# Weaving addresses and small matmuls between large matmuls, one register load per step, and two steps prepared in the preceding pass

## What was changed

It has three parts. First, the registers of a whole step (20 of them) come by one load, ahead of the last tile of the preceding step, from a table `spots` that is laid out by steps. Second, the addresses of the next tile are computed in pieces, one or two behind each large matmul, and each of the first four large matmuls is followed by one small matmul; the tile's last instruction is now the fifth large matmul. Third, the index rows, one-hot matrices, source matrices and factors of steps 0 and 1 are loaded and made at the end of the preceding pass, and for the first pass in a phase of its own ahead of the loop.

```diff
-        tile_info = sb("tile_info", [1, TILES, INFO], I16)
+        spots = sb("spots", [1, STEPS1, SPOTS], I16)
...
+            def loads_before(k):
+                return k // 3 + (0 if k % 3 < AHEAD else 1)
...
+            with phase("index_in0", "index_in1", "source_in0", "source_in1", "factor_in0", "factor_in1", "hot_ready") as (
+                    block, index_in0, index_in1, source_in0, source_in1, factor_in0, factor_in1, hot_ready):
+                @block.sync
+                def _(sp):
+                    for k in range(AHEAD):
+                        load_index(sp, k, (index_in0, index_in1))
+                    for k in range(AHEAD):
+                        load_source(sp, k, (source_in0, source_in1))
+                        load_factor(sp, k, (factor_in0, factor_in1))
+                    for sem, count in ((index_in0, 16), (index_in1, 16), (source_in0, 16), (source_in1, 16), (factor_in0, 32), (factor_in1, 32)):
+                        sp.wait_ge(sem, count)
+
+                @block.vector
+                def _(dve):
+                    for k in range(AHEAD):
+                        dve.wait_ge((index_in0, index_in1)[k], 16)
+                        for b in range(DST_BLOCKS):
+                            make_hot(k, b, hot_ready)
+
             with nc.Fori(0, 10):
...
-                        for k in range(2):
-                            load_index(k)
-                            load_source(k)
-                            load_factor(k)
                         for k in range(STEPS1 + 2):
                             if k + 2 < STEPS1:
-                                sp.wait_ge(hot_ready, (k + 1) * DST_BLOCKS)
-                                load_index(k + 2)
+                                if k >= AHEAD:
+                                    sp.wait_ge(hot_ready, (k + 1 - AHEAD) * DST_BLOCKS)
+                                load_index(sp, k + 2, index_in)
                                 if k:
...
+                        sp.wait_ge(hot_ready, (STEPS1 - AHEAD) * DST_BLOCKS)
+                        for k in range(AHEAD):
+                            load_index(sp, k, index_in)
                         pass_landed(LAST1)
+                        sp.wait_ge(chunk_done, STEPS1)
+                        sp.wait_ge(best_ready, STEPS1)
+                        for k in range(AHEAD):
+                            load_source(sp, k, source_in)
+                            load_factor(sp, k, factor_in)
+                        for i in range(AHEAD):
+                            sp.wait_ge(index_in[i], 16 * (STEPS1 // 2))
+                            sp.wait_ge(source_in[i], 16 * len(range(i, STEPS1, 3)))
+                            sp.wait_ge(factor_in[i], 32 * len(range(i, STEPS1, 3)))
...
-                        def find_blocks(n):
-
-                            k, q = divmod(n, QUADS)
-                            spots = [pe.alloc_register(f"spot{n}_{j}") for j in range(1 + SUBS)]
-                            pe.load(spots, tile_info[0:1, q * STEPS1 + k, 0:1 + SUBS])
-                            at = [pe.snap(r, donate=True, min_val=0, max_val=(HI - (1 if j else DST_BLOCKS)) * P) for j, r in enumerate(spots)]
-                            blocks = ([table[:, b * P:][:, bass.ds(at[0], P)] for b in range(DST_BLOCKS)]
-                                      + [table[:, bass.ds(a, P)] for a in at[1:]])
-                            for block in blocks:
-                                pe.lower_ap(block, for_matmul_weights=True)
-                            return blocks
-
-                        def gather(k, q, blocks):
+                        def load_spots(k):
+
+                            found = [pe.alloc_register(f"spot{k}_{j}") for j in range(QUADS * (1 + SUBS))]
+                            pe.load(found, spots[0:1, k, 0:QUADS * (1 + SUBS)])
+                            return [pe.snap(r, donate=True, min_val=0, max_val=(HI - (1 if j % (1 + SUBS) else DST_BLOCKS)) * P)
+                                    for j, r in enumerate(found)]
+
+                        def blocks_of(found, q):
+                            first, *sources = found[q * (1 + SUBS):(q + 1) * (1 + SUBS)]
+                            return ([table[:, b * P:][:, bass.ds(first, P)] for b in range(DST_BLOCKS)],
+                                    [table[:, bass.ds(a, P)] for a in sources])
+
+                        def find(blocks, b):
+                            for of in blocks:
+                                for block in of[b:b + 1]:
+                                    pe.lower_ap(block, for_matmul_weights=True)
+
+                        def gather(k, q, blocks, ahead):
                             n = k * QUADS + q
                             if n >= 3:
                                 pe.wait_ge(tile_moved, n - 2)
                             for b in range(DST_BLOCKS):
-                                if not q:
-                                    pe.wait_ge(hot_ready, k * DST_BLOCKS + b + 1)
-                                nc.tensor.matmul(acc[n % 3][:, 0:TILE], blocks[b],
-                                                 hot[k % 2][b][:, q * TILE:(q + 1) * TILE], start=(b == 0), stop=(b == DST_BLOCKS - 1))
-                            ahead = find_blocks(n + 1) if n + 1 < TILES else None
-                            if not q:
-                                pe.wait_ge(source_in[k % 3], 16 * (k // 3 + 1))
-                            for j in range(SUBS):
-                                at = q * TILE + j * P
-                                last = nc.tensor.matmul(acc[n % 3][:, TILE + j * P:TILE + (j + 1) * P],
-                                                        blocks[DST_BLOCKS + j],
-                                                        source[k % 3][:, at:at + P], start=True, stop=True)
+                                if not q and k >= AHEAD:
+                                    pe.wait_ge(hot_ready, (k - AHEAD) * DST_BLOCKS + b + 1)
+                                last = nc.tensor.matmul(acc[n % 3][:, 0:TILE], blocks[0][b], hot[k % 2][b][:, q * TILE:(q + 1) * TILE],
+                                                        start=(b == 0), stop=(b == DST_BLOCKS - 1))
+                                if ahead:
+                                    find(ahead, b)
+                                if b < SUBS:
+                                    if not q and not b and k >= AHEAD:
+                                        pe.wait_ge(source_in[k % 3], 16 * loads_before(k))
+                                    at = q * TILE + b * P
+                                    nc.tensor.matmul(acc[n % 3][:, TILE + b * P:TILE + (b + 1) * P], blocks[1][b], source[k % 3][:, at:at + P],
+                                                     start=True, stop=True)
                             last.then_inc(tile_done, 1)
-                            return ahead
 
...
-                        blocks = find_blocks(0)
+                        found = load_spots(0)
+                        blocks = blocks_of(found, 0)
+                        for b in range(DST_BLOCKS):
+                            find(blocks, b)
                         for k in range(STEPS1):
                             for q in range(QUADS):
-                                blocks = gather(k, q, blocks)
+                                if q == QUADS - 1 and k < LAST1:
+                                    found = load_spots(k + 1)
+                                ahead = blocks_of(found, (q + 1) % QUADS) if q < QUADS - 1 or k < LAST1 else None
+                                gather(k, q, blocks, ahead)
+                                blocks = ahead
                                 if q == 1 and k:
                                     sum_up(k - 1)
                             nc.tensor.drain().then_inc(chunk_done, 1)
...
+                        for k in range(AHEAD):
+                            dve.wait_ge(index_in[k], 16 * (STEPS1 // 2))
+                            dve.wait_ge(chunk_done, STEPS1 - AHEAD + k + 1)
+                            for b in range(DST_BLOCKS):
+                                make_hot(k, b, hot_ready)
```

More of the change, by code:

```diff
@@ L72 @@
 TABLE_BLOCKS = HI
-INFO = 8
+SPOTS = 24
 assert HI % DST_BLOCKS == 0 and E + BUCKETS * (P - 1) + DST_GROUPS * (TILE - P) <= SLOTS
@@ L758, in slots_by_group @@
                         link(V.scalar_tensor_tensor(sub_key[:, :], sub_group[:, :], -float(HI), sub_key[:, :], ALU.mult, ALU.add))
-                        of_tile = lambda of, j: of[:, :].rearrange("o (t j) -> o t j", j=SUBS)[:, :, j]
-                        link(V.memset(tile_info[:, :, :], 0))
-                        link(V.tensor_scalar(tile_info[:, :, 0], of_tile(sub_group, 0), float(DST_BLOCKS * P), None, ALU.mult))
+                        link(V.memset(spots[:, :, :], 0))
+                        spot_of = spots[:, :, 0:QUADS * (1 + SUBS)].rearrange("o k (q f) -> o q k f", q=QUADS)
```

(38 more changed lines are left out.)

## What the kernel has to compute

```python
def _L1_gnn_ref(signal, weights, edge_src, edge_dst, itr):      # itr = 10
    sqrt_w = jnp.sqrt(weights)[:, None]
    def step(f, _):
        up = jnp.maximum(f[edge_dst] - f[edge_src], 0.0) * sqrt_w
        inf_norm = jax.ops.segment_max(up, edge_src, num_segments=n)
        inf_norm = jnp.maximum(inf_norm, 0.0)
        return (f + inf_norm, None)
    out, _ = jax.lax.scan(step, signal, None, length=itr)
    return out
```

## The kernel as it stood

| | us |
|---|---|
| median of 3 runs (lowest, highest) | 12982.82 (12968.39, 13039.59) |
| the profiled execution, its span | 12994.92, 12993.2 |
| TensorE matmul busy in the span | 7602.8 (59%) |
| VectorE busy | 7261.9 (56%) |
| GpSimd busy | 5878.7 (45%) |
| ScalarE busy | 4537.5 (35%) |

### Profiler output for the unedited kernel

The page is one execution under the profiler, slowest core; times in us unless marked ns, Lnnn a source line. Parts: engine busy times, 40 slices in busy tenths (PEclk is TensorE's granted clock), DMA queues, the critical chain, the costliest instruction groups (busy, mean ns, idle before and its releaser), DMA issues. The chain is left out here.

```text
span 12993.2 us, 136529 instructions
## 1 busy us (share of the span) xinstructions
PE 7602.8 (59%) x43174; PEld 3601.6 (28%) x43174; DVE 7261.9 (56%) x9827; ACT 4537.5 (35%) x4359; POOL 5878.7 (45%) x5357
## 2 busy tenths in 40 slices
PE   0200047658247667676676766767675876735555
PEld 0200024324113223232232322323343433422222
DVE  7843265436246666666666666666664655643333
ACT  0000014325124444443344434444453544522333
POOL 0877537677302212122221222212476776765553
PEclk9999988779579999999999999999887987867777
DMA  0100001001276556565565655656211111110010
GB/s 20 53 1 7 1 12 29 23 18 33 79 236 184 174 168 193 165 195 166 165 193 166 190 163 171 187 168 192 79 47 40 46 44 41 46 32 19 21 24 22
DMA packets 910664, 1238.93 MB, mean 95 GB/s; under 512 B 185107, under 2 KB 647123, under 8 KB 909883
## 3 DMA queue, kind: packets, MB, share of 16 engines
q1 hardware_dynamic: 739034, 1167.97, 27.0%
q0 software_dynamic: 170848, 61.17, 4.8%
HBM read 955.93 MB, written 272.71 MB: 95 GB/s over the span
## 5 line engine op out<-in xcount | busy, mean ns | idle before, releaser
L1442 ACT ACTIVATE parts_out<-acc 96x1024 bf16<-96x1024 f32 x2320 | 2363.6, 1021 | 3326.0 <-PE acc L1406 3143.1
L1399 PE MATMUL acc<-dst_hot,parts 128*128 128x512 bf16 x11600 | 2964.3, 386 | 885.3 <-DVE dst_hot L1456 662.9
L1372 POOL DMA_INDIRECT group_best<-best_dram,best_row x1250 | 1254.3, 1003 | 4462.6 <-SPq L1339 4134.9
L909 POOL DMA_INDIRECT gathered<-table_dram,gather_index x2219 | 2497.6, 1126 | 1479.6 <-issue 720.8
L933 DVE TENSOR_SCALAR hot_space<-index_rows,node_f 128x2048 bf16<-128x2048 int16 (+1 forms) x2420 | 1683.2, 743 | 1072.8 <-remote 660.9
L1456 DVE TENSOR_SCALAR dst_hot<-dst_rows,node_f 128x2048 bf16<-128x2048 int16 x2900 | 2043.8, 741 | 255.2 <-DMA dst_rows<-slot_dst_dram 173.9
L1008 PE MATMUL bank<-hot_space,parts 128*96 128x512 bf16 x5676 | 1430.5, 408 | 533.0 <-DVE hot_space L933 334.2
L1399 PEld LDWEIGHTS acc<-dst_hot,parts 128*128 x11600 | 1012.4, 99 | 2080.7 <-DVE dst_hot L1456 659.6
L1406 PE MATMUL acc<-source,parts 128*128 128x128 bf16 x9280 | 927.4, 223 | 905.7 <-issue 899.9
L1464 DVE SCALAR_TENSOR_TENSOR risen<-rise,factor 128x512 f32<-128x512 f32 x580 | 401.2, 692 | 1589.5 <-PE rise L1419 1284.0
L1008 PE MATMUL acc<-hot_space,parts 128*96 128x512 bf16 x3828 | 940.9, 395 | 534.7 <-issue 376.0
(11 more groups left out here) (357 smaller groups left out, 6435.6 us busy)
## 6 DMA issues: line engine op xcount, KB each, us to landing
dst_rows<-slot_dst_dram SPq DMA_DIRECT2D x580, 512.0 KB
source<-source_dram SPq DMA_DIRECT2D x580, 512.0 KB
factor<-slot_weight_dram SPq DMA_DIRECT2D x580, 256.0 KB
best_dram<-best_out SPq DMA_DIRECT2D x580, 256.0 KB
scan_dram<-staged SPq DMA_DIRECT2D x110, 592.0 KB, 3.0
index_rows<-hot_index_dram SPq DMA_DIRECT2D x111, 512.0 KB, 3.7
joined<-slot_inside_dram SPq DMA_DIRECT2D x580, 64.0 KB
gathered<-table_dram,gather_index POOLq DMA_INDIRECT x2219
```

What stands on the lines that cost most here:

```text
L909: pool.indirect_dma_start(gathered[k % 2][:, t, :], None, table_dram, bass.IndirectOffsetOnAxis(ap=gather_index[o][:, at:at + 1], axis=0)) ...
L1372: pool.indirect_dma_start(group_best[:, g, h, :], None, best_dram, bass.IndirectOffsetOnAxis(ap=best_row[:, i:i + 1], axis=0)).then_inc(en ...
L1399: nc.tensor.matmul(acc[n % 3][:, 0:TILE], blocks[b], hot[k % 2][b][:, q * TILE:(q + 1) * TILE], start=(b == 0), stop=(b == DST_BLOCKS - 1))
L1442: act.activation(moved[n % (2 * QUADS)][:, :], acc[n % 3][0:SPLIT, :], ACT.Copy).then_inc(tile_moved, 1)
```

## Measured

The edit cost 11.0% of the run time.

| | us |
|---|---|
| after, median of 10 runs (lowest, highest) | 14398.43 (14348.87, 14437.14) |
| before, median of 10 runs (lowest, highest) | 12971.32 (12913.31, 13039.59) |
| ratio, 95% interval | 1.1099, 1.1073 to 1.1126 |
| the profiled execution, its span | 14380.0, 14378.1 |

The account below looks back on a forecast made before the run. The prediction took TensorE's instruction stream, register load and addresses, to bound the passes. From 12983 us it took 464 us for steps and 55 us for pass ends, giving 12464 us; it predicted 12460 us, from 11980 to 12940 us.

Parts of the forecast that it names:

- TensorE's instruction stream bounds the step: In the passes, a step of 8.31 us is set by issuing the register load and nine addresses, not by the matmuls.
- The change removes three of four loads: In each step of the passes, three of four register loads go, part of the gain from 1.58 us of "issue" idle.
- the half of 1.58 us a step: TensorE's "issue" idle before the small matmuls: half counted as gained, 0.8 us a step, 464 us over 580 steps.
- weaving covers addresses: In each step, addresses spread behind matmuls are partly covered by them; counted within the gain of 0.8 us a step.
- The preparation of two steps: Between passes, loads and matrices made beforehand take about 7 us off the wait and first matmuls, 70 us in ten passes.
- The new opening phase: Ahead of the first pass, the new phase gives back an estimated 15 us.
- The other side: In each step, twenty registers at once outlast queued matmuls: 1 us more, about 13450 us in all; chance of slower 0.14.
- the 55 us: Gain at the pass ends: 70 us in ten passes, with 15 us given back by the opening phase.

## Afterwards

### Why the prediction was wrong

**The main cause.** TensorE's instruction stream stands still while registers are loaded, for about 0.23 us per register: a load of 5 takes 1.22 us in the trace and one of 20 takes 4.74 us (medians). So one load of 20 costs nearly as much as four of 5, which take 4.90 us, and it costs it in one piece. That piece outlasted the matmuls that were queued: TensorE stood still for some 3.3 us once in a step (in the step looked at, 3.34 us within a load of 4.86; in the median step the moves of tiles 2 and 3 lay 5.34 us apart instead of 1.84), and the chip then granted it the 1.2 GHz level for the matmuls behind the gap. Against the kernel before, TensorE's idle time before the matmuls of the tiles grew by 768 us and its busy time by 657 us, together the 1427 us within the spread of the runs. Putting the one load of 20 in place of four of 5 and nothing else made the kernel 6.5% slower (13820 us against 12979); splitting the changed kernel's load into four took it from 14398 to 13425 us, into two of 10 to 13437; taking all loads out took it to 12190 us. Of the difference between the changed kernel and the one with four loads, spans of 14378.1 and 13424.4 us, 792 us are busy time of TensorE, the slower clock, and 151 us are idle time before the large matmuls (2559.3 against 2408.5).

The Trainium skill, in the page Runtime: NRT & Kernel Launch, section Instruction fetch mechanics, says of the runtime's own register loads, which the page has as loads from HBM, that they take about 200 ns per register even in bulk. The loads here are from SBUF, and the trace comes near that figure, with 0.23 us per register; no run here loads registers from HBM.

**Step by step.**

- That TensorE's instruction stream bounds the step was right: with no load, but the same matmuls and all the addresses, the time between tiles 0 and 1 fell from 2.02 to 1.30 us and the kernel, without weaving, to 12425 us (5.0% below before). Of the 2.02 us the load takes 1.22, and the four address instructions, 0.13 us apart, about 0.53.
- "The change removes three of four loads" is the step that failed. It counts a load as a price by itself. The same 20 registers are loaded in a step, and the stream pays by the register: the loads of a step take 4.74 us instead of 4.90 (medians). So 0.15 us a step was saved in the stream, and the half of 1.58 us a step that the sum took for it, 464 us, has the wrong sign, since the one long load left TensorE without work.
- That weaving covers addresses was counted as the rest of the gain. The wait before the small matmuls was not theirs: without loads it is 178.2 us of 905.7, with the addresses still in one piece, and the tile takes 1.30 us woven or not. Beside loads the addresses do take their part of the stream, but weaving can't take them out of it. The kernel without loads is 6.1% below the kernel before when woven and prepared, and 5.0% when neither.
- With loads the weaving costs: four loads of 5 registers in the woven and prepared kernel take 3.5% more than in the kernel before (ratio 1.0351), although its loads are no longer (1.23 us against 1.22). A step, from tile to tile by ScalarE's moves, takes 8.69 us before and 9.54 us woven (means of all steps), 0.85 us more, or about 490 us in 580 steps, beside 446 measured and some 40 gained at the ends of the passes. Of the 0.85 us, 0.44 lie across the drain at the end of a step. Before, five large matmuls stood in one row ahead of each load; in the woven order the load ahead of tile 1 follows the drain directly, and TensorE was idle for 1.53 us there, with the load running for 1.22 us of it. Between the other tiles the addresses are the likely part: the trace has four address instructions to a tile before, which start 0.13 us apart, and five woven, 0.14 us apart. That is an estimate of 0.18 us more of the stream for a tile, where the medians between tiles 0, 1, 2 and 3 grew by 0.14 to 0.16 us. No run took this part away by itself.
- The preparation of two steps was to give 7 us at the end of a pass, from the wait and from the first matmuls. At the nine ends of passes that the trace holds TensorE waited 39.3 to 41.8 us before, and 40.4 to 42.8 us after the change: it no longer waits for one-hot matrices, but the stream loads its 20 registers first, for 4.73 us at the end looked at where 5 registers took 1.22. With two loads of 5 in the same place the wait was 38.1 to 39.8 us. From the last tile's move in a pass to the first one's in the next, the wait and the first matmuls together, the mean went from 51.8 us to 50.4 with the change and to 47.5 with four loads in a step: 1.4 and 4.2 us, and not 7. The new opening phase was sized about right at 15 us: ahead of the first pass TensorE was idle for 277.7 us instead of 264.3. Timeline of TensorE at the beginning of a pass, in the kernel with four loads:

```profile
4279.41 0.58 PE L1447 MATMUL acc<-dst_hot,parts 128*128 128x512 bf16 x1 [38.88 <-issue]
```

- The other side was named for what it was, a load that costs by the register and outlasts the queue, but it was sized at 1 us a step and given a chance of 0.14. (By its own terms 12983 us and 580 steps of 1 us make 13563 us, and 13508 without the 55 us, where it says 13500 and 13450.) A step went from 8.31 to 10.9 us in the steps looked at, 2.6 us more. Part of it is the idle time of the long load, and the rest is the clock, which no term of the sum held: tile 3 of a step runs from 5414.98 us at 0.50, and behind the gap of 2.33 us in the kernel with the one load alone five matmuls took 2.29 us instead of 1.24.

### What to carry to other kernels

Addresses that come from data are paid in the engine's instruction stream by the register, so fewer loads of more registers save next to nothing; fewer registers should, by the price of each, though the runs here took away either none or all. Bring such loads to where much work is already queued on the engine, in pieces that this work outlasts, and never one big load in a dense stretch. (Of two loads of 10 in a step, the one issued behind the matmuls of the subtraction left TensorE idle for 0.69 us, the other for 2.05.) And when an engine is idle on "issue", find out which instruction it is: the trace can list the register instructions under their own lines, with their times, and a run without the suspect shows what it is worth. Here both point at the load and not at the addresses.

### What the runs showed of the hardware that was not expected

- A register load from SBUF held TensorE's stream for 0.29 us with 1 register, 1.22 us with 5, 2.49 us with 10 and 4.74 us with 20 (medians): about 0.23 us per register, and by estimate 0.05 us for the load itself.
- Behind an idle time of 3.34 us (the changed kernel) and of 2.33 us (one load alone) the traced tile ran at a granted clock of 0.50, the 1.2 GHz level; behind 2.05 us, in the kernel with two loads, it ran at 1.00.
- In the kernels without loads the nine addresses of a tile, in one piece between large and small matmuls, cost TensorE almost nothing: a tile takes 1.30 us with them in one piece and with them spread.
